# A decoder layer on eight cores: pieces of 32 rows in loads of queries and keys, another order in the first steps of two attentions, and semaphores cleared and preset inside the stages

## The diff under test

Semaphores of all stages are made ahead. The presets of a stage and the clearing of the one before move from the seams into a running stage, on GpSimd; one barrier of each seam goes with them. Each load of queries or keys that was one or two transfers becomes four of 32 rows. In self-attention the first keys are cast on ScalarE and one of their low parts is made on GpSimd. In cross-attention the identity's load comes after the first queries and keys, the table is sent and loaded before v, digits and hot rows, table 1 is cleared on GpSimd, only the constant half of v is set, and the eight gate products of the first quad alternate between two PSUM areas.

```diff
-def open_block(nc, ctx, sems):
-    def clear():
-        for s, _ in sems:
-            nc.gpsimd.sem_clear(s)
-        nc.all_engine_barrier()
-    for s, at_first in sems:
-        if at_first:
-            nc.gpsimd.sem_inc(s, at_first)
-    nc.all_engine_barrier()
-    ctx.callback(clear)
-    return ctx.enter_context(nc.Block())
+def set_out(nc, coming):
+    for s, at_first in coming:
+        if at_first:
+            nc.gpsimd.sem_inc(s, at_first)
+def wipe(nc, finished):
+    for s, _ in finished:
+        nc.gpsimd.sem_clear(s)
+def hand_over(nc, finished, coming):
+    wipe(nc, finished)
+    set_out(nc, coming)
...
# every stage: semaphores first, then
+        finished, coming = yield sems
+        block = ctx.enter_context(nc.Block())
...
+            hand_over(nc, finished, coming)      # in its gpsimd part
+    yield
...
# self-attention
                 for dst, src in ((q4[s], q_heads), (k4[s], k_heads)):
-                    rows = src[bass.ds(i, 1)].rearrange("a d t -> (a d) t").unsqueeze(0).to_broadcast([4, DH, SEQ])
-                    sp.dma_start(dst[:, :], rows).then_inc(s_qk4[s], 16)
+                    for band in range(4):
+                        sp.dma_start(dst[band * DH:(band + 1) * DH, :], src[i]).then_inc(s_qk4[s], 16)
...
-            dve.wait_ge(s_qk4[0], 32)
+            dve.wait_ge(s_qk4[0], 128)
             nc.vector.tensor_copy(qs[0][:, :], q4[0][:, :]).then_inc(s_first, 1)
-            nc.vector.tensor_copy(ks[0][:, :], k4[0][:, :]).then_inc(s_first, 1)
             dve.wait_ge(s_first, 2)
-            for stack, whole, low in ((qs[0], q4[0], slice(64, 128)), (ks[0], k4[0], slice(32, 64)), (ks[0], k4[0], slice(96, 128))):
+            for stack, whole, low in ((qs[0], q4[0], slice(64, 128)), (ks[0], k4[0], slice(32, 64))):
...
+            act.wait_ge(s_qk4[0], 128)
+            nc.scalar.activation(ks[0][:, :], k4[0][:, :], ACT.Copy).then_inc(s_first, 1)
...
+            pool.wait_ge(s_first, 2)
+            nc.gpsimd.tensor_tensor(ks[0][96:128, :], k4[0][96:128, :], ks[0][96:128, :].bitcast(F32), ALU.subtract).then_inc(s_parts, 1)
+            hand_over(nc, finished, coming)
             for i in range(1, A_HEADS):
                 parts(i, i % 2)
...
# cross-attention
+        def gates_in(i, n):
+            return gate_ps[:, :] if i or n % 2 == 0 else score_ps[:, 0:4, :].rearrange("p k q -> p (k q)")
...
-                for part in range(2):
-                    q_rows = q_parts[part, rows, (i % 2) * QUAD:(i % 2 + 1) * QUAD].unsqueeze(0).to_broadcast([2, D_HEAD, QUAD])
-                    sp.dma_start(q[i % 3][part * 64:(part + 1) * 64, :].bitcast(F32), q_rows).then_inc(s_q[i % 3], 16)
+                for band in range(4):
+                    q_rows = q_parts[band // 2, rows, (i % 2) * QUAD:(i % 2 + 1) * QUAD]
+                    sp.dma_start(q[i % 3][band * 32:(band + 1) * 32, :].bitcast(F32), q_rows).then_inc(s_q[i % 3], 16)
...
-                for turn in range(2):
-                    sp.dma_start(k[head % 2][turn * 64:(turn + 1) * 64, :].bitcast(F32), k_parts[:, rows, :]).then_inc(s_k[head % 2], 16)
+                for band in range(4):
+                    sp.dma_start(k[head % 2][band * 32:(band + 1) * 32, :].bitcast(F32), k_parts[band % 2, rows, :]).then_inc(s_k[head % 2], 16)
...
+                if i == 1:
+                    sp.wait_ge(s_blankodd, 1)
                 sp.wait_ge(s_tablerows, 64 * (i + 1))
...
-            sp.dma_start(ident[:, :], ident_dram).then_inc(s_const, 16)
             sp.dma_start(emb[:, 8:8 + NPOS], pos_emb.unsqueeze(0).to_broadcast([4, D_HEAD, NPOS])).then_inc(s_const, 16)
             load_q(0)
             load_k(0)
+            sp.dma_start(ident[:, :], ident_dram).then_inc(s_const, 16)
             load_q(1)
-            sp.wait_ge(s_blank, 5)
+            send_tables(0, 0)
+            sp.wait_ge(s_blank, 2)
+            load_table(0, 0)
             load_v(0, 0)
-            send_tables(0, 0)
             send_digits(0, 0)
             load_hot(0, 0, 0)
             load_hot(0, 0, 1)
-            load_table(0, 0)
...
             dve.wait_ge(s_init, 6)
+            nc.vector.memset(table[0][:, :, :, :], 0.0).then_inc(s_blank, 1)
             for s in range(2):
-                nc.vector.memset(v[s][:, :, :], 1.0).then_inc(s_blank, 1)
-                nc.vector.memset(table[s][:, :, :, :], 0.0).then_inc(s_blank, 1)
+                nc.vector.memset(v[s][:, :, D_HEAD:], 1.0).then_inc(s_blank, 1)
...
+            nc.gpsimd.memset(table[1][:, :, :, :], 0.0).then_inc(s_blankodd, 1)
...
             spread(0, 0, 0)
+            hand_over(nc, finished, coming)
             for i in range(QUADS):
                 step(i, i % 2)
...
# after the last stage
+        wipe(nc, of_experts)
+        nc.all_engine_barrier()
```

More of the change, by code:

```diff
@@ L112, in one_row, with norm_semaphores, norm_buffers @@
     return a.rearrange("(a n) -> a n", a=1)
[L115 to L119, removed]
+def norm_semaphores(sem, name):
+    t = {n: slots(sem, f"{name}_{n}") for n in ("s_stats", "s_mv", "s_var", "s_std", "s_rstd")}
     t["s_held"] = sem(f"{name}_held")
     return t
+def norm_buffers(sb, name, t):
+    for n, m in (("stats", 6), ("mv", 2), ("std", 1), ("rstd", 1)):
+        t[n] = [sb(f"{name}_{n}{x}", [128, m]) for x in range(2)]
 def norm_measure(nc, dve, t, x, j, rows):
@@ L151, in build_memory_projections @@
         sb, ps, sem, sems = allocators(nc, ctx)
+        s_w, s_wv, s_ones, s_tokens = sem("m_w"), sem("m_wv"), sem("m_ones"), slots(sem, "m_tokens", 0)
+        s_high = sem("m_high")
+        s_acc = [sem(f"m_acc{n}") for n in range(4)]
+        s_sb = [sem(f"m_sb{n}", 1) for n in range(4)]
+        s_out = [sem(f"m_outs{n}", 16) for n in range(4)]
+        finished, coming = yield sems
         wk, wv = (sb(f"m_w{n}", [128, KT, D]) for n in "kv")
@@ L249, in _ @@
         def _(pool):
-            pass
+            hand_over(nc, finished, coming)
+    yield
 def row_tile(a, j, x):
@@ L276, in build_self_projections @@
         sb, ps, sem, sems = allocators(nc, ctx)
+        s_xT, s_mmq, s_mmk, s_mmv = (sem(f"s_{n}") for n in ("sxT", "smmq", "smmk", "smmv"))
+        s_xn, s_turn, s_evq, s_evk, s_evv = (slots(sem, f"s_s{n}") for n in ("xn", "turn", "evq", "evk", "evv"))
+        s_x, s_xnout, s_outq, s_outk, s_outv = (dma_slots(sem, f"s_s{n}") for n in ("x", "xnout", "outq", "outk", "outv"))
+        norm = norm_semaphores(sem, "s_n")
+        finished, coming = yield sems
         w, bias, bias_v, ident = weights
@@ L284, in build_self_projections @@
         v_ps = [ps(f"s_vps{x}", [128, D]) for x in range(2)]
[L285 to L289, removed]
+        norm_buffers(sb, "s_n", norm)
+        block = ctx.enter_context(nc.Block())
         PAIRS = ROW_TILES // 2
@@ L439, in _, with build_self_attention @@
         def _(pool):
-            pass
-def build_self_attention(nc, q_heads, k_heads, v_heads, ctx_rows, ident_dram, next_loads, next_in):
+            hand_over(nc, finished, coming)
+    yield
+def build_self_attention(nc, q_heads, k_heads, v_heads, ctx_rows, ident_dram):
     with ExitStack() as ctx:
         sb, ps, sem, sems = allocators(nc, ctx)
+        s_const, s_ones = sem("a_const"), sem("a_ones_set")
+        s_qk4, s_v = slots(sem, "a_qk4", 0), slots(sem, "a_vload", 0)
+        s_first, s_high, s_parts = sem("a_sfirst"), sem("a_shigh"), sem("a_sparts")
+        s_peak, s_max, s_neg, s_row = (sem(f"a_s{n}") for n in ("peak", "max", "neg", "row"))
+        s_score, s_exp, s_pv, s_taken, s_turned, s_rden, s_norm = (
+            sem(f"a_s{n}") for n in ("score", "exp", "pv", "taken", "turned", "rden", "norm"))
+        s_out = slots(sem, "a_out", 0)
+        finished, coming, next_loads, next_in = yield sems
         ident = sb("a_ident", [128, 128])
@@ L687, in parts @@
             def parts(i, s):
-                pool.wait_ge(s_qk4[s], 32 * (i // 2 + 1))
+                pool.wait_ge(s_qk4[s], 128 * (i // 2 + 1))
                 r = i % STACKS
@@ L721, in build_self_output @@
         sb, ps, sem, sems = allocators(nc, ctx)
+        s_ones = sem("o_ones")
+        s_sum, s_cn, s_turn, s_cT, s_f, s_x1, s_x1n, s_turn2, s_x1T, s_q, s_qhigh, s_qsb = (
+            slots(sem, f"o_s{n}") for n in ("sum", "cn", "turn", "cT", "f", "x1", "x1n", "turn2", "x1T", "q", "qhigh", "qsb"))
+        s_att, s_xr, s_x1out, s_qout = (dma_slots(sem, f"o_s{n}") for n in ("att", "xr", "x1out", "qout"))
+        n1, n2 = norm_semaphores(sem, "o_n1"), norm_semaphores(sem, "o_n2")
+        finished, coming = yield sems
         w_f, w_q, bf_row, bq_row, ident = weights
@@ L727, in build_self_output @@
         turn_ps, f_ps, turn2_ps, q_ps = ([ps(f"o_{n}{x}", [128, KT, 128]) for x in range(2)] for n in ("tps", "fps", "t2ps", "qps"))
[L728 to L733, removed]
+        norm_buffers(sb, "o_n1", n1)
+        norm_buffers(sb, "o_n2", n2)
+        block = ctx.enter_context(nc.Block())
         @block.sync
@@ L917, in build_cope_attention @@
```

(93 more changed lines are left out.)

## The computation

```python
x = x + self_attention(layernorm(x))          # 16 heads of 32, scale 8, softmax over 1024 keys
x = x + cross_attention(layernorm(x), ctx)    # 16 heads of 32, with contextual positions:
#   logits = Q K^T / sqrt(32)
#   gates  = sigmoid(logits)
#   pos    = min(reversed cumulative sum of gates over the keys, 63)
#   table  = Q @ pos_emb                      # 64 entries to a query
#   logits + table interpolated between floor(pos) and ceil(pos), then softmax and @ V
x = x + experts(layernorm(x))                 # one expert of eight for a sentence
```

## Where the time went without the edit

| what | value |
|---|---|
| median of 3 runs | 2488.13 us (2485.32 to 2582.5) |
| the profiled execution | 2486.12 us, its span 2484.4 us |
| spans of the eight cores | 2465.0 to 2484.4 us |
| granted TensorE clock, means of the cores | 0.943 to 0.950 |
| busy: PE, DVE, ACT, POOL | 89%, 73%, 50%, 61% of the span |
| DMA | 167.02 MB, mean 67 GB/s |

### Profiler output for the unedited kernel

One profiled execution on the slowest core, in us unless ns is written; L12 is line 12 of the kernel. 1 busy time (PEld: TensorE's weight loads), 2 busy tenths in 40 slices (PEclk: granted clock), 3 DMA queues, 4 the chain that ended last, 5 costly groups with the idle time before them and its releaser, 6 DMA issues. The chain is left out here.

```text
span 2484.4 us, 36348 instructions; the slowest of 8 cores (2465.0 to 2484.4 us)
## 1 busy us (share of the span) xinstructions
PE 2205.3 (89%) x12336; PEld 1524.0 (61%) x12336; DVE 1812.1 (73%) x3148; ACT 1246.2 (50%) x2174; POOL 1513.9 (61%) x1323
## 2 busy tenths in 40 slices
PE   7794999998782799999999999999999999999664
PEld 3572454554451677777777777777777777777431
DVE  2244445452333799999999999999999999999444
ACT  0241333333112476677667667667667667766210
POOL 0001334331002688888898888898898888888222
PEclk9896999999795899999999999999999999999876
DMA  8443111120332435424334335334344234432051
GB/s 201 90 98 101 45 60 51 56 55 20 110 94 44 68 54 53 75 55 55 71 58 57 62 63 60 56 67 62 52 71 62 51 67 65 53 63 38 11 151 64
DMA packets 491654, 167.02 MB, mean 67 GB/s; under 512 B 417730, under 2 KB 447170, under 8 KB 491470
## 3 DMA queue, kind: packets, MB, share of 16 engines
q1 hardware_dynamic: 473038, 162.60, 34.6%
q10 hardware_dynamic: 18432, 2.11, 0.6%
HBM read 117.14 MB, written 47.45 MB: 66 GB/s over the span
## 5 line engine op out<-in xcount | busy, mean ns | idle before, releaser
L1570 POOL TENSOR_TENSOR c_total<-c_total,c_over 128x384 f32<-128x384 f32 (+3 forms) x896 | 838.3, 936 | 144.6 <-DVE c_over L1472 32.1
L1311 ACT ACTIVATE c_over<-c_place,c_thresholds 128x384 f32<-128x384 f32 (+4 forms) x1024 | 556.6, 611 | 43.1 <-POOL c_place L1560 39.1
L1158 PEld LDWEIGHTS c_pickps<-c_table,c_hot 128*128 128x128 f32 x4096 | 490.6, 193 | 112.0 <-issue 67.8
L1158 PE MATMUL c_pickps<-c_table,c_hot 128*128 128x112 f32 x4096 | 499.7, 276 | 39.9 <-DVE c_over L1469 23.3
L1472 DVE TENSOR_TENSOR c_over<-c_over,c_pickps 128x384 f32<-128x384 f32 (+3 forms) x896 | 341.4, 452 | 0.0
L1560 POOL TENSOR_TENSOR c_place<-c_place 128x1024 f32<-128x1024 f32 (+1 forms) x128 | 268.4, 2119 | 39.4 <-DVE c_place L1431 39.4
L694 POOL CAST a_q<-a_q 128x1024 fp32r<-128x1024 f32 x15 | 15.6, 1041 | 433.9 <-DMA a_k<-t_ka 433.9
L1550 POOL TENSOR_TENSOR c_place<-c_place 128x512 f32<-128x512 f32 x192 | 246.3, 1283 | 48.3 <-ACT c_place L1294 29.7
L676 ACT ACTIVATE a_probs<-a_turnedps 128x1024 f32<-128x1024 f32 x128 | 131.2, 1025 | 287.0 <-PE a_turnedps L570 287.0
L1447 DVE COPY_PREDICATED c_pickps<-c_upper,c_pickps 128x256 f32<-128x256 uint32 (+1 forms) x256 | 199.8, 826 | 60.7 <-PE c_pickps L1158 60.4
L621 DVE TENSOR_REDUCE a_max<-a_peakps 128x1 f32<-128x1024 f32 x128 | 153.6, 1222 | 120.6 <-PE a_peakps L557 120.2
(11 more groups left out here) (217 smaller groups left out, 3538.6 us busy)
## 6 DMA issues: line engine op xcount, KB each, us to landing
c_digits<-t_digits SPq DMA_DIRECT2D x128, 256.0 KB
t_tables<-c_tablesb SPq DMA_DIRECT2D x128, 128.0 KB
c_table<-t_tables SPq DMA_DIRECT2D x256, 56.0 KB, 6.0
a_q<-t_qa SPq DMA_DIRECT2D x16, 512.0 KB
a_k<-t_ka SPq DMA_DIRECT2D x16, 512.0 KB
c_q<-t_qb SPq DMA_DIRECT2D x64, 128.0 KB
c_k<-t_kb SPq DMA_DIRECT2D x32, 256.0 KB
t_kb<-m_out SPq DMA_DIRECT2D x16, 256.0 KB, 4.1
```

The costliest lines, as they stand in the source:

```text
L1158: mm = nc.tensor.matmul(pick_ps[:, h, :, 0:WIDTH], hot[t % 2][:, h, :], table[s][:, t * 16 + h, :, :], start=True, stop=True)
L1311: nc.scalar.activation(over[x][:, at:at + keys, :], place[s][:, key:key + keys, t * QT:(t + 1) * QT], ACT.Relu, scale=sign, bias=threshold ...
L1570: nc.gpsimd.tensor_tensor(a, a, b, ALU.add).then_inc(s_add, 1)
```

## Measured

Faster: a run takes 3.2% less time than it did.

| | before | after |
|---|---|---|
| time, median | 2496.40 us (4 runs, 2485.32 to 2582.50) | 2414.41 us (4 runs, 2411.68 to 2515.60) |
| ratio after / before, 95% interval | | 0.9682 [0.9616, 0.9748] |
| profiled execution, its span | 2486.12 us, 2484.4 us | 2414.00 us, 2412.3 us |
| spans of the cores | 2465.0 to 2484.4 us | 2398.4 to 2412.3 us |
| granted TensorE clock, means of the cores | 0.943 to 0.950 | 0.954 to 0.960 |

The highest value of each row of times is an execution in a slower state of the chip (in that of after, the cores of one die took 2502 to 2514 us at a granted clock of 0.90), and the ratios and the times told of experiments leave such executions out.

What follows compares the result with a forecast made beforehand. No engine was taken as full where the change acts: stages run one after another, their starts bound by loads, setup and memory round trips. Self-attention 8 us, cross-attention 22 us and seams 18 us sum to 48 us, so 2440 us, range 2424 to 2461 us.

Steps and rivals of the forecast that it cites:

- The steady stretches keep their work, so only starts gain: Stretches behind the stage starts: their work stays, so time saved at the starts should reach the end; no gain counted there.
- Four pieces spread over more DMA engines and land after 8 us: Self-attention's start: 1 MB in four 32-row pieces lands about 8 us after the start; 16.2 us passed to the cast before.
- Splitting casts and low parts over three engines gives 1.5 us: Self-attention's start: splitting the cast and low parts gives 1.5 us, some perhaps returned; 8 us counted for the whole start.
- Cross-attention's first pick comes 22 us earlier: Cross-attention's start: table's load before digits 11.1 us, gates about 6 us earlier, two PSUM areas 5 us; sum 22 us.
- 3 us for each of six seams: Seams between stages: clears, presets and second barrier given 3 us each, 18 us in all; called the largest doubt.
- Twice the issues on the sync queue could delay tables and digits by 2 us a quad: Cross-attention's 32 quads: strongest way to the other side; 2 us each eats the 48 us, ending at about 2504 us.

## Review

### Why the prediction was wrong

The prediction said 2440 us, a gain of 48 us; the change gave 73 us against the near runs of before. **The gain has four sources: the seams between the stages (31.6 us), the start of cross-attention (20.1 us), the steady heads of self-attention (11.5 us by the cores' medians, 15.4 us in the profiled executions) and the start of self-attention (8.6 us). Two of them were missed or mis-sized: the steady heads were counted as 0, and the seams as 18 us.** The two together are 25 us more than was counted, which is the error.

- **"The steady stretches keep their work, so only starts gain."** This step failed. The heads' work stayed, but in the kernel before their pace was set by a path through the load. A head's queries and keys took 15.8 us from the issue of the load to the cast, and then 9.4 us of casts and low parts on GpSimd; that makes 25.2 us for one head and 23.3 to 25.3 us over heads 3 to 15. The first products with them, the peaks, begin 22.2 to 23.1 us after the issue where nothing delays them. So PE waited for GpSimd's last low part 11 times, 13.2 us in all (22.9 us counted at its weight loads), and a head took 24.2 us. With the loads in pieces of 32 rows the time from issue to cast fell to 8.4 to 9.2 us, the wait was gone, and a head took 23.2 us. The pieces alone, put into the kernel before, brought the stretch from 358.5 to 343.9 us and the time down by 18 us together with the start of the stage. A sign was in the page before:

```profile
L694 POOL CAST a_q<-a_q 128x1024 fp32r<-128x1024 f32 x15 | 15.6, 1041 | 433.9 <-DMA a_k<-t_ka 433.9
```

  GpSimd stood idle for 433.9 us in all before these 15 casts, until the keys' load had landed. It was busy for only 9.4 of a head's 24.2 us, which makes it look as if its waits cost nothing; what mattered was that PE in turn waited for it.
- **"Four pieces spread over more DMA engines and land after 8 us."** Right: 7.5 us instead of 16.2 us. The old transfer ran at a DMA share of 0.25 with an outermost count of 4, the one with a count of 2 at 0.13, and the new ones at 0.97 to 1.01. Cut by columns into as many pieces, the loads stayed at 0.26 and the kernel at a ratio of 1.0004. The Trainium skill has this rule in *DMA: Bandwidth & Descriptors*, section *Rules for kernel authors*: an outermost dimension smaller than 16, such as a leading broadcast, confines a transfer to at most that many engines. The trace agrees, with shares of 0.25 and 0.13.
- **"Splitting casts and low parts over three engines gives 1.5 us."** Wrong, in a small term: from the cast to the first peak product 5.7 us pass after the change and 5.2 us before. The low part that VectorE kept took 3.25 us instead of 1.22 us, beside GpSimd's 3.37 us. The start of self-attention gained 8.6 us, all of it from the load, near the 8 us that were counted: the total is close because the load gave 8.7 us and the split took 0.5 us back, not as the terms had it. With the pieces alone, without the new split, the start took 23.9 us against 24.6 us.
- **"Cross-attention's first pick comes 22 us earlier."** Right in its mechanism, 2 us too much: 20.1 us. By steps on the profiled cores, the gates begin 3.9 us earlier (6 counted), they take another 4.6 us less from the first product to the last read-out (5 counted for two PSUM areas), and the table's load no longer ends last, 11.0 us (11.1 counted). With the table's load put back behind the digits the first pick moved from 42.1 to 52.6 us. With the loads of cross-attention's queries and keys put back it moved to 53.8 us, because the identity waits behind them. The two PSUM areas were not run alone; the 4.6 us are read from the two traces.
- **"3 us for each of six seams."** The mechanism was right and this term of the sum was too small: 5.3 us each, 31.6 us in all. With the clearing, the presets and two barriers put back between the stages the kernel took 2440.0 us, against 2410.3 us with only one barrier more at each seam, on the same chip. One barrier is 1.6 us over six seams, so the two that went are about 3 us. The rest is the semaphore instructions, which run one after another on GpSimd while the other engines wait: 375 of them, 28.8 us in the profile of the kernel before, 0.08 us each. The estimate took one seam of 7.5 us, with 55 of these instructions, and split it by guess; it did not count them, though one seam has 107 and gained 8.7 us while another has 35 and gained 3.0 us. It also reckoned with one barrier less a seam, and two went.
- **"Twice the issues on the sync queue could delay tables and digits by 2 us a quad."** It did not happen: from the first to the last pick of cross-attention 1505.2 us pass, against 1504.9 us before.

A small part of the steady gain is clock. In the kernel before, the two longest of PE's waits for GpSimd (2.9 and 2.6 us) were each followed by 4 us at a mean granted clock of 0.60 and 0.57, and the means over those two heads were 0.94. In the kernel after it is 1.00 in every head but the first. At 6% of 24.2 us each, that is an estimated 3 of the 15.4 us on the profiled cores.

### What to carry to other kernels

Read the DMA share of a stretch in which one load runs alone: 0.25 or 0.13 says that it uses 4 or 2 of the 16 engines, and cutting it so that rows are outermost makes it faster without more bytes. Before calling a stage full of matmuls indifferent to its loads, add up the path of one buffer (issue, landing, split) and set it beside the time from that issue to the first use, as the other work leaves it; when the path is longer (here up to 25.3 against 22.2 us), the load sets the pace, though the engine that splits looks idle. A seam between stages is priced first by counting the semaphore instructions on its one engine (28.8 of the 31.6 us here), and only then by the engines' meeting.

### What the runs showed of the hardware that was not expected

- A semaphore instruction of GpSimd at a seam costs 0.08 us (28.8 us for those of six seams), and one more barrier of all engines 0.3 us in five seams of six and nothing in the first.
- A VectorE subtraction of 32x1024 elements took 1.22 us alone (in the kernel before) and 3.25 us while GpSimd ran the like of it (3.37 us). The rows of the kernel after:

```profile
198.38 3.37 POOL L718 TENSOR_TENSOR a_k<-a_k 32x1024 fp32r<-32x1024 f32 x1 [197.87 <-ACT a_k L694]
...
199.59 3.25 DVE L672 TENSOR_TENSOR a_k<-a_k 32x1024 fp32r<-32x1024 f32 x1
```

  The subtraction is done at 202.84 us, 1.1 us after GpSimd's at 201.75 us. GpSimd's own took 3.37 us where two of the kind took 4.79 us in the steady heads, 2.4 us each, and its first 1.2 us ran beside another subtraction of VectorE, which took its usual 1.22 us. The Trainium skill, *SBUF — State Buffer*, section *SBUF: two separate sides*, says that a VectorE operation with two inputs in that memory and a GpSimd operation that reads it exclude each other for a whole instruction. The trace agrees: the 3.37 us fit a wait for VectorE of about 1 us and 2.4 us of work, and the 3.25 us fit a wait until GpSimd ended and then 1.1 us of work; no run here separates them further.
- At the start of self-attention the pieces of 32 rows ran at 197 to 205 GB/s, with all 16 engines busy, where the loads at a share of 0.25 had 87 to 103 GB/s and those at 0.13 about 50 GB/s: twice the engines gave twice the rate, but four times those gave only twice again.
